# Scaling B and C of a head together, and turning two heads' pairs at a time, in a hybrid scan-attention block on one core

### Which function is being tuned?

```python
B_proj, C_proj = sel[..., :H*N], sel[..., H*N:2*H*N]         # each (B, T, 8, 128)
z0 * cos - z1 * sin, z0 * sin + z1 * cos                       # for both, angle per step and head
h = alpha * h + beta * Bx_prev + gamma * (u outer B);  y = h . C
x = x + rmsnorm(y) @ out_proj_w.T
# then, in turn: x + ffn(layernorm(x)), x + attention(layernorm(x)), x + ffn(layernorm(x))
```

### What was edited?

The columns of the selection weight are laid out anew, so that one bank holds B and C of heads 0 and 1 side by side, and the other those of heads 2 and 3. ScalarE scales 256 columns in one operation, eight operations a unit in place of sixteen. GpSimd still has four operations of 256 columns a unit, but its first two now make B and C of heads 0 and 1 and its last two those of heads 2 and 3; they are placed where the ones of B and of C were. The transposes of B wait for all four.

```diff
+        turned_bc = two("turned_bc", 2 * HH * N)
+        b_of, c_of = ([[turned_bc[k][:, N * (2 * q + z):N * (2 * q + z) + N] for q in range(HH)] for k in range(2)] for z in range(2))
...
-            def add_b(c, k):
-                pool.wait_ge(bs_act, n + 1)
-                after(pool, tb_pe, n - 1)
+            def rotate(c, k, pair):
+                pool.wait_ge(second_act if pair else first_act, n + 1)
+                after(pool, tc_pe, n - 1)
                 if has_state(c, k - 2):
                     after(pool, s_pe, n - 1)
-                rotate(bn[h], bc[h], bs[h]).then_inc(bn_pool, 1)
+                half = slice(2 * N * 2 * pair, 2 * N * 2 * (pair + 1))
+                out, zc, zs = (a[:, half].rearrange("p (q j n) -> p j q n", q=4, j=2) for a in (turned_bc[h], by_cos[h], by_sin[h]))
+                pool.tensor_tensor(out[:, 0], zc[:, 0], zs[:, 1], ALU.subtract)
+                pool.tensor_tensor(out[:, 1], zc[:, 1], zs[:, 0], ALU.add).then_inc(turn_pool, 1)
...
-            def add_c(c, k):
-                pool.wait_ge(c_act, n + 1)
-                after(pool, tc_pe, n - 1)
-                rotate(cn[h], cc_[h], cs[h]).then_inc(cn_pool, 1)
...                                     # GpSimd, odd unit
-                        add_b(c, k)
+                        rotate(c, k, 0)
                     at_span(pieces, c, k, 0.37, 0.481, first)
                     if ok(k) and has_state(c, k):
                         weigh_u(c, k)
                     at_span(pieces, c, k, 0.481, 0.593, first)
                     if ok(k, 1):
-                        add_c(c, k)
+                        rotate(c, k, 1)
...                                     # ScalarE
-                for q in (2 * part, 2 * part + 1):
-                    for dst, at in ((bc, COS), (bs, SIN)):
-                        last = act.activation(dst[h][:, N * q:N * q + N], bank(BK_B)[:, N * q:N * q + N], ACT.Copy,
-                                              scale=scalars(c, k)[:, at + HH * h + q:at + HH * h + q + 1])
+            def by_angle(c, k, q, src):
+                for dst, at in ((by_cos, COS), (by_sin, SIN)):
+                    last = act.activation(dst[k % 2][:, 2 * N * q:2 * N * q + 2 * N], src, ACT.Copy,
+                                          scale=scalars(c, k)[:, at + HH * (k % 2) + q:at + HH * (k % 2) + q + 1])
...                                     # TensorE
             def turn_b(c, k):
-                pe.wait_ge(bn_pool, n + 1)
+                pe.wait_ge(turn_pool, 2 * n + 2)
                 after(pe, cT_act, n)
-                turn(BK_T, [bn[h][:, N * q:N * q + N] for q in range(HH)]).then_inc(tb_pe, 1)
+                turn(BK_T, b_of[h]).then_inc(tb_pe, 1)
```

More of the change, by code:

```diff
@@ L338, in hybrid_block @@
         drow = two("drow", 4 * P)
-        bc, bs, cc_, cs = ([turned[:, 1024 * m + 512 * k:1024 * m + 512 * k + 512] for k in range(2)] for m in range(4))
-        bn, cn = two("bn", HH * N), two("cn", HH * N)
+        by_cos, by_sin = ([turned[:, 2048 * m + 1024 * k:2048 * m + 1024 * k + 1024] for k in range(2)] for m in range(2))
+        turned_bc = two("turned_bc", 2 * HH * N)
+        b_of, c_of = ([[turned_bc[k][:, N * (2 * q + z):N * (2 * q + z) + N] for q in range(HH)] for k in range(2)] for z in range(2))
         bT_both, cT_both = sb("bT", [P, 2, HH * P]), sb("cT", [P, 2, HH * P])
@@ L383, in hybrid_block @@
         arow_in, drow_in = [sem("arow_in0"), sem("arow_in1")], [sem("drow_in0"), sem("drow_in1")]
-        b_pe, c_pe, u_pe, tb_pe, tc_pe, g_pe = (sem(n) for n in ("b_pe", "c_pe", "u_pe", "tb_pe", "tc_pe", "g_pe"))
+        first_pe, second_pe, u_pe, tb_pe, tc_pe, g_pe = (sem(n) for n in ("first_pe", "second_pe", "u_pe", "tb_pe", "tc_pe", "g_pe"))
         y_pe, s_pe, o_pe = sem("y_pe"), sem("s_pe"), sem("o_pe")
@@ L388, in hybrid_block @@
         s_dve, q_dve, o_dve = (sem(n) for n in ("s_dve", "q_dve", "o_dve"))
-        bs_act, c_act, bT_act, cT_act, u_act, ysq_act = (sem(n) for n in ("bs_act", "c_act", "bT_act", "cT_act", "u_act", "ysq_act"))
-        band_pool, bn_pool, cn_pool, wu_pool = sem("band_pool"), sem("bn_pool"), sem("cn_pool"), sem("wu_pool")
+        first_act, second_act, bT_act, cT_act, u_act, ysq_act = (sem(n) for n in ("first_act", "second_act", "bT_act", "cT_act", "u_act", "ysq_act"))
+        band_pool, turn_pool, wu_pool = sem("band_pool"), sem("turn_pool"), sem("wu_pool")
         f_red, f_prod, g_prod = sem("f_red"), sem("f_prod"), sem("g_prod")
@@ L653, in band_of @@
                                   vals.unsqueeze(2).broadcast_to([P, HH, P // 2, 2]), ALU.mult).then_inc(band_pool, 1)
-            def add_c(c, k):
-                h, n = k % 2, UNITS * c + k
-                pool.wait_ge(c_act, n + 1)
-                after(pool, tc_pe, n - 1)
-                rotate(cn[h], cc_[h], cs[h]).then_inc(cn_pool, 1)
             def weigh_u(c, k):
@@ L778, in step @@
                     if ok(k, 1):
-                        add_c(c, k)
+                        rotate(c, k, 1)
                     at_span(pieces, c, k, 0.593, 1, first)
-            add_b(0, 0)
-            add_c(0, 0)
+            rotate(0, 0, 0)
+            rotate(0, 0, 1)
             band_of(0, 0)
@@ L854, in x_high @@
                 act.wait_ge(xt_in[b % 2], 16 * (NB // 2 * c + b // 2 + 1))
-                after(act, c_pe, 2 * (NB * c + b) - 2)
+                after(act, second_pe, 2 * (NB * c + b) - 2)
                 evac(xt_hi[b % 2], xt[b % 2]).then_inc(xh_act, 1)
@@ L922, in u_out @@
                 evac(u_nat[i2], bank(BK_M)).then_inc(u_act, 1)
-            def b_turn(c, k, part):
-                h, i2, n = k % 2, (k // 2) % 2, UNITS * c + k
+            def by_angle(c, k, q, src):
+                for dst, at in ((by_cos, COS), (by_sin, SIN)):
+                    last = act.activation(dst[k % 2][:, 2 * N * q:2 * N * q + 2 * N], src, ACT.Copy,
+                                          scale=scalars(c, k)[:, at + HH * (k % 2) + q:at + HH * (k % 2) + q + 1])
+                return last
@@ L927, in b_turn, with first_turn @@
+            def first_turn(c, k, part):
+                n = UNITS * c + k
                 if part == 0:
-                    act.wait_ge(b_pe, n + 1)
+                    act.wait_ge(first_pe, n + 1)
                     if not first_chunk(c):
                         scalars_ready(act, c, k)
-                    after(act, bn_pool, n - 1)
-                for q in (2 * part, 2 * part + 1):
-                    for dst, at in ((bc, COS), (bs, SIN)):
-                        last = act.activation(dst[h][:, N * q:N * q + N], bank(BK_B)[:, N * q:N * q + N], ACT.Copy,
-                                              scale=scalars(c, k)[:, at + HH * h + q:at + HH * h + q + 1])
+                    after(act, turn_pool, 2 * (n - 1))
+                last = by_angle(c, k, part, bank(BK_B)[:, 2 * N * part:2 * N * part + 2 * N])
@@ L936, in b_turn, with second_turn @@
                 if part == 1:
-                    last.then_inc(bs_act, 1)
-            def c_turn(c, k, part):
-                h, i2, n = k % 2, (k // 2) % 2, UNITS * c + k
+                    last.then_inc(first_act, 1)
+            def second_turn(c, k, part):
+                n = UNITS * c + k
                 if part == 0:
[L943 to L950, removed]
+                    act.wait_ge(second_pe, n + 1)
+                last = by_angle(c, k, 2 + part, bank(BK_C)[:, 2 * N * part:2 * N * part + 2 * N])
@@ L951, in c_turn @@
                 if part == 1:
-                    last.then_inc(c_act, 1)
+                    last.then_inc(second_act, 1)
             def bT_out(c, k):
@@ L1088, in step @@
                     if ok(k + 1, 1):
-                        c_turn(c, k + 1, 0)
+                        second_turn(c, k + 1, 0)
                     at_span(pieces, c, k, 0.088, 0.206, first)
                     if ok(k + 1, 1):
-                        c_turn(c, k + 1, 1)
+                        second_turn(c, k + 1, 1)
                     at_span(pieces, c, k, 0.206, 0.265, first)
@@ L1104, in step @@
                     if ok(k + 1, 1):
-                        b_turn(c, k + 1, 0)
+                        first_turn(c, k + 1, 0)
                     if ok(k + 1, 1):
-                        b_turn(c, k + 1, 1)
+                        first_turn(c, k + 1, 1)
                     if ok(k):
@@ L1122, in step @@
                     if ok(k + 2, 1):
-                        b_turn(c, k + 2, 0)
+                        first_turn(c, k + 2, 0)
                     at_span(pieces, c, k, 0.667, 0.909, first)
                     if ok(k + 2, 1):
-                        b_turn(c, k + 2, 1)
+                        first_turn(c, k + 2, 1)
                     if ok(k + 1):
@@ L1134, in _ @@
             act.wait_ge(pa, PA["packed"])
[L1135 to L1138, removed]
+            first_turn(0, 0, 0)
+            first_turn(0, 0, 1)
+            second_turn(0, 0, 0)
+            second_turn(0, 0, 1)
```

(33 more changed lines are left out.)

### What does the profiler show before the change?

The page is one execution under the profiler, slowest core; times in us unless marked ns, Lnnn a source line. Parts: engine busy times, 40 slices in busy tenths (PEclk is TensorE's granted clock), DMA queues, the critical chain, the costliest instruction groups (busy, mean ns, idle before and its releaser), DMA issues. The chain is left out here.

```text
span 591.6 us, 12827 instructions
## 1 busy us (share of the span) xinstructions
PE 515.5 (87%) x3932; PEld 429.8 (73%) x3932; DVE 472.1 (80%) x1093; ACT 481.8 (81%) x1481; POOL 435.4 (74%) x570
## 2 busy tenths in 40 slices
PE   5978999999999889799999889899998787888285
PEld 4857888887887768678887777688777665766283
DVE  6665577677767999997767999997649999964897
ACT  3799999999998987879998887789998879863301
POOL 7347777978678697877678796977778776763772
PEclk9998999999999999999999999999999999998799
DMA  8832122122122201132111211332110212100001
GB/s 199 229 106 60 61 77 98 60 81 82 55 61 61 60 25 61 61 95 89 49 57 61 61 50 36 96 96 96 62 59 38 63 59 61 38 19 2 1 1 37
DMA packets 52302, 39.36 MB, mean 67 GB/s; under 512 B 7301, under 2 KB 48010, under 8 KB 52234
## 3 DMA queue, kind: packets, MB, share of 16 engines
q1 hardware_dynamic: 45898, 35.39, 20.2%
q10 hardware_dynamic: 6336, 3.15, 1.9%
HBM read 33.44 MB, written 4.46 MB: 64 GB/s over the span
## 5 line engine op out<-in xcount | busy, mean ns | idle before, releaser
L949 ACT ACTIVATE turned<-ps,sct 128x128 f32<-128x128 f32 x376 | 110.4, 445 | 0.0
L934 ACT ACTIVATE turned<-ps,sct 128x128 f32<-128x128 f32 x368 | 102.9, 432 | 5.5 <-issue 5.1
L1295 DVE TENSOR_TENSOR_SCAN lmat<-arow,band 128x512 f32<-128x512 f32 x64 | 85.2, 1336 | 3.6 <-POOL band L652 3.6
L631 POOL TENSOR_TENSOR cn<-turned 128x256 f32<-128x256 f32 x64 | 54.3, 848 | 40.5 <-ACT turned L949 40.5
L1303 DVE TENSOR_TENSOR mmat<-ps,lmat 128x512 f32<-128x512 f32 x64 | 43.9, 687 | 44.1 <-PE ps L1837 43.8
L1837 PE MATMUL ps<-cT,bT 128*128 128x128 f32 x512 | 70.5, 281 | 9.0 <-DVE state L1334 6.2
L1837 PEld LDWEIGHTS ps<-cT,bT 128*128 128x128 f32 x512 | 63.4, 191 | 15.8 <-issue 14.4
L631 POOL TENSOR_TENSOR bn<-turned 128x256 f32<-128x256 f32 x64 | 51.8, 809 | 27.4 <-PE ps L1869 17.0
L840 ACT ACTIVATE area<-ps 128x256 f32<-128x256 f32 (+1 forms) x72 | 36.8, 578 | 31.2 <-PE ps L2079 6.2
L1742 PE MATMUL ps<-w_sel_hi,xt_hi 128*128 128x512 f32 x128 | 59.0, 461 | 0.8 <-ACT turned L949 0.8
L1869 PE MATMUL ps<-wu,bn 128*128 128x128 f32 x384 | 53.7, 283 | 4.0 <-DVE mmat L1303 3.9
(11 more groups left out here) (272 smaller groups left out, 1418.0 us busy)
## 6 DMA issues: line engine op xcount, KB each, us to landing
arow<-alpha_rows SPq DMA_DIRECT2D x32, 512.0 KB, 3.6
drow<-decay_rows SPq DMA_DIRECT2D x64, 128.0 KB, 3.0
area<-in_L_attn_a_x_dram SPq DMA_DIRECT2D x4, 512.0 KB, 6.2
xT_rows<-turned SPq DMA_DIRECT2D x4, 512.0 KB, 5.7
xt<-xT_rows SPq DMA_DIRECT2D x32, 64.0 KB, 2.5
area<-in_L_attn_a_x_dram ACTq DMA_DIRECT2D x6, 256.0 KB, 3.2
out_dram<-area ACTq DMA_DIRECT2D x6, 256.0 KB, 2.4
area<-L_attn_a_sel_proj_w_dram SPq DMA_DIRECT2D x2, 512.0 KB, 6.6
```

Source lines behind the costliest of these rows:

```text
L631: pool.tensor_tensor(out[:, 0], zc[:, 0], zs[:, 1], ALU.subtract)
L934: last = act.activation(dst[h][:, N * q:N * q + N], bank(BK_B)[:, N * q:N * q + N], ACT.Copy, scale=scalars(c, k)[:, at + HH * h + q:at + ...
L949: last = act.activation(dst[h][:, N * q:N * q + N], bank(BK_C)[:, N * q:N * q + N], ACT.Copy, scale=scalars(c, k)[:, at + HH * h + q:at + ...
L1295: dve.tensor_tensor_scan(lmat[h], arow[i2][:, HH * P * h:HH * P * (h + 1)], band[h], 0.0, ALU.mult, ALU.add).then_inc(l_dve, 1)
```

### What were the times without the change?

| | |
|---|---|
| median of 3 runs | 592.22 us (592.03 to 595.56) |
| span of the profiled execution | 591.6 us |
| TensorE matmul busy | 515.5 us, 87% |
| ScalarE busy | 481.8 us, 81% |
| VectorE busy | 472.1 us, 80% |
| GpSimd busy | 435.4 us, 74% |

### Faster or slower?

Slower: a run takes 4.9% more time than it did.

The changed kernel takes 622.59 us (median of 4 runs, 619.55 to 628.2) against 593.13 us before (median of 4): a ratio of 1.0488, 95% interval 1.0403 to 1.0573. It is slower by about 29 us.

What follows compares the result with a forecast made beforehand. The prediction held that no single engine bounds the kernel: ScalarE with TensorE fills some stretches, VectorE others. From 592.2 us it took a 9 us gain and added an 8 us loss: about 591 us, range 581 to 604.

Steps and rivals of the forecast that it cites:

- ScalarE's saved work: ScalarE's scalings: sixteen 128-column operations a unit become eight of 256 columns, 4.7 us to 3.5, 75 us in 64 units, mostly becoming idle time.
- The gain, 9 us: TensorE: 4 us of its idle time beside a full ScalarE, plus 5 of the 14.1 us its C transposes wait for ScalarE.
- Where the wait bites: Transposes of B needing all four GpSimd operations: TensorE stands some 2 us in odd units with the product between pairs; loss 8 us.
- eight times: Odd units with the attention product between GpSimd's pairs: the order recurs twice a chunk, 16 us of stalls at most.
- About half of it hidden: Of the at most 16 us of TensorE's stalls, about half is hidden, since VectorE is the busy engine there.
- The way to the other side: Waits of B not hidden and recurring without a product: 16 us and a few more lost against 4 gained, about 604 us; slower 0.30.

### Why was the prediction wrong?

The prediction said 591 us, 581 to 604; the change took the kernel to 622.59 us from 593.13, a ratio of 1.0488 (1.0403 to 1.0573).

The scan goes through 64 units, 16 in each of four chunks; a unit is four heads over 128 time steps. GpSimd's first pair of operations now makes B and C of the first two heads, its second pair those of the other two.

**The main cause of the outcome** is that TensorE's transposes of B, which had waited for two of GpSimd's operations, now wait for four. Added alone to the kernel before, this wait takes it to 620.01 us, a ratio of 1.0397. In the changed kernel TensorE stands 35.8 us ahead of the transposes of B for GpSimd, in the kernel with the wait alone 36.6 us; when GpSimd makes all of B first and B waits for two operations, TensorE's waits for GpSimd are 5.3 us and the ratio is 1.0077.

One part stays open. The wait alone (1.0397) and ScalarE's wide scalings alone (0.9924) multiply to 1.032, and the change gave 1.0488, some 10 us more. The changed kernel was not run again beside them, and the kernel before was 4 us slower in their session (597.13 us), so how much of this is real isn't known. But the kernel that makes all of B first was run beside the wide scalings alone, and it took 8.4 us more (600.38 against 592.01 us), so some cost beside the wait is likely.

**ScalarE's saved work: right in kind.** The forecast was 75 us less work and nearly all of it idle. The scalings' busy time fell by 89 us (295.0 to 206.1, all groups of them), ScalarE's own by 67.

**The gain, 9 us: twice too high.** With the 256-column scalings put alone into the kernel before, the ratio was 0.9924, a gain of 4.5 us. The forecast took TensorE's idle time beside a full ScalarE, and part of its wait for ScalarE. That wait did fall, from 14.1 to 4.3 us, but waits for VectorE's products took half of that place, and from unit 18 to unit 63 that kernel needs 367.7 us against 365.2 (at a clock of 0.98 against 1.00): nothing was gained where the attention's pieces run.

**Where the wait bites: the step that failed.** The prediction put the loss at 8 us; the wait alone cost about 24. It counted stalls of 2 us only at units whose attention product stands between the two pairs, "eight times", and said that elsewhere the second pair ends about when B is wanted. The stall at the unit it read was sized rightly (2.09 us against 2). But the pipelined attention has no pieces in the first chunk, so there are six such units, five of them with a stall of 1.7 us or more, 12.4 us together. Seven units without the product stalled as long, 17.4 us. In unit 19 GpSimd comes late from the roots of a layer norm, which wait for VectorE, and in the kernel before B was ready only 0.3 us ahead of its transposes; the second pair was ready 2.9 us behind the first in the changed kernel, and TensorE stood for all of it. With the two products moved behind the second pair the ratio is still 1.0362, and with the second pair straight behind the first 1.0301. The forecast asked what stands between the pairs; it had to ask, unit by unit, when the second pair would be ready.

The trace of the kernel before answers that. In unit 19 its transposes of B start at 164.31 us, and GpSimd's fourth operation ends at 166.88, 2.57 us later; the stall was 2.90. In unit 27, without a product, it is 1.89 us, and the stall 1.77; in unit 29, with one, 3.12 and 3.00. Where the fourth operation ended behind the start of B's transposes, these times add up to 41 us over the 64 units; the changed kernel's waits are 35.8.

**"About half of it hidden": not the error.** With the wait alone the stalls are 36.6 us and the loss about 24, but part of that loss is matmuls at a lower clock. From unit 18 to unit 63 the changed kernel's TensorE waits 33.8 us for the second pair, and its idle time grows by 11.7 us only (37.2 to 48.9), so two thirds of the waiting took the place of other waits. The reason given, that VectorE is the busy engine there, bears out in part: with the wait alone TensorE's waits for VectorE's products and states fell from 17.8 to 6.4 us, and its wait for ScalarE's copy of B from 14.1 to 7.2. But a stall holds VectorE up as well, since its next products wait for scores and projections that stand behind the stalled transposes in TensorE's order: in the 6 us behind the stall of unit 19 VectorE is busy 0.08 us.

**The clock: put at nothing.** The prediction had no term for TensorE's granted clock. From unit 18 to unit 63 its mean was 1.00 before and 0.95 after, and TensorE's busy time on the same matmuls grew from 328.0 to 346.2 us, 18.2 of the 29.9 us lost there. It fell behind stalls: it was at the lower level, 0.50 (1.2 of 2.4 GHz), from 168 to 172 us behind the stall of unit 19, where it was 1.00 throughout in the kernel before. Unit 19's scores start 5.8 us later behind unit 18's than before; unit 35's, with an equal stall of 2.90 us and the clock at 1.00, 2.7 us later behind unit 34's. With TensorE given dummy transposes ahead of such waits, units 18 to 63 took 385.7 us in place of 395.1 at a clock of 0.99, about 9 us less; the dummies also cost 5.5 us ahead of unit 18, and that kernel took 620.99 us. So the clock carries between some 9 and 18 of the 29.9 us, read from one profile of each kernel. The clock also moves without the change: in one session five runs of the kernel before at a mean clock of 0.984 to 0.988 took 591.7 to 593.6 us, and two at 0.965 took 599.4 and 599.5. The Trainium skill, "TensorE: Matmul & The Clock Gate", section "What's actually happening", says that the clock is set by how busy the array has been of late; the trace agrees, with the reserve that of two stalls of 2.90 us only one was followed by the lower level.

**The way to the other side** named in the prediction, stalls that are not hidden and recur without a product, is half of what happened: they recurred, at 36 us and not "16 and a few more", most of their length was hidden, and the lower clock behind them took the kernel past its 604 us to 622.

### What carries over to other kernels?

When an operation is regrouped so that a consumer needs all parts where half sufficed, look at the consumer in every unit of the order: how long behind its start was the other half ready. Here those times, read from the trace of the kernel before, added up to 41 us, against 35.8 us of new waits. A stall of TensorE can also lower its clock: here TensorE's busy time on the same matmuls grew by 18.2 us, while most of the waiting itself took the place of other waits. And relief of an engine that shares its limit with another is worth little: 67 us less work for ScalarE was worth 4.5 us.

### What did the runs show of the hardware?

- ScalarE's scaling of 256 columns took 0.40 us against 0.29 for 128 (busy time per operation of a group), so joining two saved 0.18 us.
- The same 3,932 matmuls were busy 515.5 us before and 534.8 us after, at mean granted clocks of 0.986 and 0.953. From unit 18 to unit 63 TensorE was busy 328.0 us at a clock of 1.00 (kernel before), 339.0 at 0.97 (with the wait alone) and 346.2 at 0.95 (changed). Busy time grew as the clock fell. The Trainium skill, "Trainium Kernel Development and Optimization", section "Performance Expectations", calls matmul busy time a bad metric for the distance to the limit; the trace agrees: TensorE's share hardly moved, 87% to 86%, while the kernel lost 5%.
- One of GpSimd's additions of 256 columns took 1.64 us in place of 0.73, in the same place of unit 19 in both kernels (164.55 before, 163.30 after). VectorE's scan of 512 columns ran beside it in both (1.56 us from 164.11 before, 1.58 us from 162.84 after), and the addition ended 0.5 us behind the scan. That the scan holds it up is not shown by a run; it lengthens the second pair just where B now waits for it.
- The clock's lower level began during, or within 1.3 us behind, eight of the changed kernel's twelve stalls of 1.8 to 3.2 us. It did not behind the other four (2.09, 1.77, 2.90 and 1.79 us), so the length of the stall alone does not decide it.
